# Second attention's energies and residual part in one product of 192 columns, with new orders of work

## What was changed

The energies and the residual part of a pair share their stationary rows `x1c`; both now come from one product whose moving operand `gr` holds the 128 columns of `g` and 64 columns of scaled `Wskip` plus identity. The result of two chunks goes to banks 1 and 2 (set 0), that of the other two to the second wide pair of banks (set 1); maxima, their scaling and exponentials go by set, and ScalarE copies the residual part to SBUF. In the loop, three FFN chunks stand ahead of the value sums, and the orders of PE, VectorE, ScalarE and GpSimd change as shown. The score maxima turn through another bank. In the start, weight loads wait for earlier loads, the latent mean takes one product after a VectorE sum, and VectorE clears `qst`.

```diff
-        xwk, xwq, wvbd, wsbd = [cross[:, k * P:(k + 1) * P] for k in range(4)]
+        xwk, xwq, wvbd = [cross[:, k * P:(k + 1) * P] for k in range(3)]
+        wskip = cross[:, 3 * P:3 * P + CD]
+        ident2 = cross[:, 3 * P + CD:4 * P]
...
+        def sets(k):
+
+            half = X if k == 0 else W[1]
+            return half[:].rearrange("p (b m) -> p b m", b=2)[:, :, 0:2 * SET].rearrange("p b (c m) -> p b c m", m=SET)
+
+        def chunks(k):
+
+            return (2, 3) if k == 0 else (0, 1)
...
             sp.dma_start(front[:], io["front"]).then_inc(s["ld_front"], 16)
+            sp.dma_start(xin[0][:], x_d[0:P, :]).then_inc(ld_x[0], 16)
+            sp.wait_ge(ld_t[0], 16)
+            sp.nop(nofuse=True)
...
                 p0_rstd(0, 0)
-                for u in range(2):
-                    nc.gpsimd.memset(qst[u][:].bitcast(mybir.dt.uint32), 0).then_inc(s["qst_zero"], 1)
                 p1_q(0, 0)
                 p1_values(0, 0)
...
-            def p4_exp(n, u, b):
-
-                act.wait_ge(s["nmx1"], done(n, u))
+            def p4_exp(n, u, k):
+
+                act.wait_ge(s[f"nmx1_{k}"], done(n, u))
                 if has(n, u, 1):
                     act.wait_ge(s["pT"], done(n, u, 1))
-                for c in range(DC):
-                    fin = nc.scalar.activation(ex[:, b, c * P:(c + 1) * P], W[1][:, b * 512 + c * P:b * 512 + (c + 1) * P], ACT.Exp,
-                                               bias=nmx1[:, b, c:c + 1], scale=float(CD) ** -0.5)
-                fin.then_inc(s[f"ex_{b}"], 1)
+                for b in range(2):
+                    for i, c in enumerate(chunks(k)):
+                        fin = nc.scalar.activation(ex[:, b, c * P:(c + 1) * P], sets(k)[:, b, i, 0:CM], ACT.Exp,
+                                                   bias=nmx1[:, b, c:c + 1], scale=float(CD) ** -0.5)
+                fin.then_inc(s[f"ex_{k}"], 1)
+
+            def p4_skip(n, u, k):
+
+                c0 = chunks(k)[0]
+                act.wait_ge(s[f"xa_{k}"], done(n, u))
+                if has(n, u, 1):
+                    act.wait_ge(s["x2T"], done(n, u, 1))
+                nc.scalar.copy(sk[:, c0:c0 + 2].rearrange("p c b s -> p b c s"), sets(k)[:, :, :, CM:SET]).then_inc(s[f"sk_{k}"], 1)
...
+                out_load()
                 p1_lat(0, 0)
-                ffn_load(0)
                 p1_lat(0, 1)
-                cross_load()
                 p1_qT(0, 0)
                 p1_c(0, 0)
+                act.wait_ge(q_out[0], 16)
+                act.nop(nofuse=True)
+                ffn_load(0)
+                cross_load()
...
             def step(r, n):
 
                 if n[1] is not None:
                     p1_lat(n[1], 1 - r)
+                if n[4] is not None:
+                    p3_center(n[4], r)
                 if n[4] is not None:
                     p4_gv(n[4], r)
                 if n[3] is not None:
...
                     p4_load(n[3], 1 - r)
                 if n[5] is not None:
                     p5_x2(n[5], 1 - r)
-                if n[3] is not None:
-                    p3_exp(n[3], 1 - r, 0)
                 if n[1] is not None:
                     p1_qT(n[1], 1 - r)
                 if n[1] is not None:
                     p1_c(n[1], 1 - r)
+                if n[4] is not None:
+                    p4_exp(n[4], r, 0)
+                    p4_skip(n[4], r, 0)
+                if n[3] is not None:
+                    p3_exp(n[3], 1 - r, 0)
                 if n[2] is not None:
                     p2_max(n[2], r)
                 if n[4] is not None:
-                    p4_exp(n[4], r, 0)
-                if n[4] is not None:
                     p4_exp(n[4], r, 1)
+                    p4_skip(n[4], r, 1)
                 if n[3] is not None:
                     p3_ctx(n[3], 1 - r)
                 if n[4] is not None:
                     p4_weights(n[4], r)
-                if n[3] is not None:
-                    p3_center(n[3], 1 - r)
...
+                nc.vector.tensor_reduce(wsum[:], wlat.rearrange("p c k -> p k c"), AX_X, ALU.add).then_inc(s["wsum"], 1)
...
             def p4_max(n, u):
 
-                dve.wait_ge(s["xa"], done(n, u))
-                if has(n, u, 1):
-                    dve.wait_ge(s["nmx1"], done(n, u, 1))
-                nc.vector.tensor_reduce(mx1[:].rearrange("p b c -> p (b c)"), W[1][:].rearrange("p (c m) -> p c m", m=CM),
-                                        AX_X, ALU.max).then_inc(s["mx1"], 1)
+                for k in range(2):
+                    c0 = chunks(k)[0]
+                    dve.wait_ge(s[f"xa_{k}"], done(n, u))
+                    if has(n, u, 1):
+                        dve.wait_ge(s[f"nmx1_{k}"], done(n, u, 1))
+                    nc.vector.tensor_reduce(mx1[:, :, c0:c0 + 2], sets(k)[:, :, :, 0:CM], AX_X, ALU.max).then_inc(s[f"mx1_{k}"], 1)
 
             def p4_rmat(n, u):
 
...
                 if not has(n, u, 1):
                     dve.wait_ge(s["ld_cross"], 16)
                 if has(n, u, 1):
-                    dve.wait_ge(s["skip"], done(n, u, 1))
-                nc.vector.scalar_tensor_tensor(rmat[:], wsbd, rs2[u][:], identf[:], ALU.mult, ALU.add).then_inc(s["rmat"], 1)
+                    dve.wait_ge(s["xa_1"], done(n, u, 1))
+                nc.vector.scalar_tensor_tensor(gr[:, CM:SET], wskip, rs2[u][:], ident2, ALU.mult, ALU.add).then_inc(s["rmat"], 1)
...
+                dve.wait_ge(s["sk_0"], done(n, u))
+                dve.wait_ge(s["sk_1"], done(n, u))
                 if has(n, u, 2):
                     dve.wait_ge(s["ffn"], done(n, u, 2))
-                nc.vector.tensor_tensor(x2T[u][:].rearrange("p c t -> p (c t)"), M[1][:],
+                nc.vector.tensor_tensor(x2T[u][:].rearrange("p c t -> p (c t)"), sk[:].rearrange("p c b k -> p (c b k)"),
...
+                    nc.vector.memset(qst[u][:].bitcast(mybir.dt.uint32), 0).then_inc(s["qst_zero"], 1)
...
                     p5_y_halves(n[5], 1 - r)
                 elif n[5] is not None:
                     p5_y(n[5], 1 - r)
-                if n[4] is not None and not final(n[4], r):
-                    p4_rmat(n[4], r)
+                if n[1] is not None:
+                    p2_max(n[1], 1 - r, 1)
                 if n[3] is not None:
                     p3_x1(n[3], 1 - r)
-                if n[1] is not None:
-                    p2_max(n[1], 1 - r, 1)
                 if n[4] is not None and not final(n[4], r):
                     p4_x2(n[4], r)
+                if n[3] is not None:
+                    p4_rmat(n[3], 1 - r)
...
-                for c in range(DC):
-                    ins = mm(M[1][:, 0:32], mean512[:], wlat[:, c], start=(c == 0), stop=(c == DC - 1))
-                ins.then_inc(s["mean_ps"], 1)
+                pe.wait_ge(s["wsum"], 1)
+                mm(M[1][:, 0:32], mean512[:], wsum[:], start=True, stop=True).then_inc(s["mean_ps"], 1)
...
+                pe.wait_ge(s["v"], done(n, u))
                 pe.wait_ge(s["g"], done(n, u))
+                pe.wait_ge(s["rmat"], done(n, u))
                 pe.wait_ge(s["x1c"], done(n, u))
-                for c in range(DC):
-                    for b in range(2):
-                        rows = slice(64 * b, 64 * b + 64)
-                        col = b * 512 + c * P
-                        ins = mm(W[1][:, col:col + P], x1c[u][rows, c * P:(c + 1) * P], g[rows, :], start=True, stop=True)
-                ins.then_inc(s["xa"], 1)
-
-            def p4_turn(n, u, b):
+                for k in range(2):
+                    for i, c in enumerate(chunks(k)):
+                        for b in range(2):
+                            rows = slice(64 * b, 64 * b + 64)
+                            ins = mm(sets(k)[:, b, i, :], x1c[u][rows, c * P:(c + 1) * P], gr[rows, :], start=True, stop=True)
+                    ins.then_inc(s[f"xa_{k}"], 1)
+
+            def p4_turn(n, u, k):
 
                 if not has(n, u, 1):
                     pe.wait_ge(s["mx0_0"], done(n, u, -2))
...
                     pe.wait_ge(s["e0_0"], done(n, u, -1))
                 else:
                     pe.wait_ge(s["pvn"], done(n, u, 1))
-                pe.wait_ge(s[f"ex_{b}"], done(n, u))
-                for c in range(DC):
-                    ins = tr(W[0][:, b * 512 + c * P:b * 512 + (c + 1) * P], ex[:, b, c * P:(c + 1) * P], identf[:])
-                if b == 1:
+                pe.wait_ge(s[f"ex_{k}"], done(n, u))
+                for b in range(2):
+                    for c in chunks(k):
+                        ins = tr(W[0][:, b * 512 + c * P:b * 512 + (c + 1) * P], ex[:, b, c * P:(c + 1) * P], identf[:])
+                if k == 1:
                     ins.then_inc(s["pT"], 1)
-                elif final(n, u):
-                    ins.then_inc(s["pT_first"], 1)
-
-            def p4_skip(n, u):
-
-                if not last(n, u):
-                    pe.wait_ge(s["ctx_lo"], done(n, u, -1))
-                else:
```

(100 more changed lines are left out.)

57 lines of the change are left out of this document (25 added, 32 removed).

## What the kernel has to compute

```python
x = x + attn(layernorm(x))          # 32 heads of 4 latents, V and output product folded
x = x + xattn(layernorm(x), ctx)    # per batch, up = layernorm(x): (64, 512), ctx: (64, 128)
x = x + ffn(layernorm(x))           # W, bias and 8 LoRA pairs

def xattn(up, ctx):
    q, k, v = Wq @ up, Wk @ ctx, Wv @ ctx
    energy = q.T @ k / sqrt(64)             # 512 x 128
    x = softmax(energy, axis=-1) @ v.T      # 512 x 64
    return Wskip @ up + x.T
```

## The kernel as it stood

| | before |
|---|---|
| median of 3 runs | 291.77 us |
| profiled execution's own time | 291.19 us |
| its span in the trace | 289.4 us |
| TensorE matmul busy | 263.5 us (91%) |
| VectorE / ScalarE / GpSimd busy | 191.4 / 145.1 / 122.7 us |
| TensorE busy in 100 to 226 us | 122.1 of 126 us |
| from one output product (L1231) to the next, 131.22 to 146.64 | 15.42 us |
| TensorE busy in 0 to 15, 15 to 30, 30 to 45, 45 to 60 us | 10.7, 10.7, 13.0, 11.9 us |
| mean granted TensorE clock | 0.988 (0.77 in 15 to 30 us) |

### Its profile

How to read it: one execution, slowest core, us unless ns; L and a number is a source line. 1 busy time by engine, 2 the same in 40 slices (tenths; PEclk the granted TensorE clock), 3 DMA queues, 4 the chain that set the end, 5 groups by cost and what they waited for, 6 DMA issues and landing times.

```text
span 289.4 us, 7772 instructions
## 1 busy us (share of the span) xinstructions
PE 263.5 (91%) x2534; PEld 159.0 (55%) x2534; DVE 191.4 (66%) x409; ACT 145.1 (50%) x350; POOL 122.7 (42%) x326
## 2 busy tenths in 40 slices
PE   6759888799999999999999999999999999989796
PEld 5324554565647474646464656556474746454554
DVE  2637636685959596777777686959595957646543
ACT  1114355664655646555637273656546465554350
POOL 2742442352635445362727171726354443422122
PEclk9995999999999999999999999999999999999999
DMA  7875622304243342525151514133332222010002
GB/s 252 310 243 116 181 72 47 136 25 143 76 105 113 75 143 52 168 44 165 37 178 26 164 48 154 48 103 112 97 118 61 84 58 87 8 48 0 36 2 72
DMA packets 30599, 29.02 MB, mean 100 GB/s; under 512 B 17040, under 2 KB 19472, under 8 KB 30576
## 3 DMA queue, kind: packets, MB, share of 16 engines
q1 hardware_dynamic: 26336, 24.00, 27.9%
q10 hardware_dynamic: 4240, 4.72, 4.8%
HBM read 22.55 MB, written 6.16 MB: 99 GB/s over the span
## 4 chain that ended last, share of the span: by engine, by line
PE 61%; DVE 20%; issue 8%; ACT 7%; DMA 1%; POOL 1%; DVEq 1%; ACTq 0%; POOLq 0%
PE bank L1315 19%; DVE mx L869 8%; PE bank L1231 6%; PE bank L1200 6%; PE wide L1184 3%; DVE x L901 3%; PE wide L1265 3%; DVE st L903 3%; PE bank L1207 2%; PE bank L1221 2%; PE bank L1080 2%; PE wide L1252 2%; PE wide L1294 2%; ACT p L631 2%; PE bank L1279 2%
## 5 line engine op out<-in xcount | busy, mean ns | idle before, releaser
L1315 PE MATMUL bank<-weff,x2T 128*128 128x512 f32 x120 | 61.3, 613 | 0.8 <-ACT x2s L690 0.8
L393 POOL TENSOR_TENSOR ve<-mv,epsc 128x1 f32<-128x1 f32 x48 | 9.2, 192 | 98.3 <-DVE mv L908 93.5
L631 ACT ACTIVATE p<-wide,zero 128x1024 f32<-128x1024 f32 x32 | 35.9, 1123 | 16.0 <-PE wide L1184 16.0
L869 DVE TENSOR_REDUCE mx<-wide 128x16 f32<-128x1024 f32 x32 | 38.9, 1220 | 3.2 <-PE wide L1157 3.0
L659 ACT ACTIVATE ex<-wide,nmx 128x128 f32<-128x128 f32 x128 | 34.5, 376 | 1.6 <-POOL nmx L469 1.5
L669 ACT ACTIVATE x1c<-x,nmean 128x512 f32<-128x512 f32 x16 | 11.6, 722 | 44.7 <-POOL nmean L462 44.7
L1315 PEld LDWEIGHTS bank<-weff,x2T 128*128 128x128 f32 x120 | 19.3, 190 | 20.3 <-issue 18.9
L395 POOL TENSOR_TENSOR rs<-ve,mhalf 128x1 f32<-128x1 f32 x48 | 26.4, 551 | 3.8
L901 DVE TENSOR_TENSOR x<-bank,x0b 128x512 f32<-128x512 f32 x16 | 11.1, 692 | 24.3 <-PE bank L1231 24.3
L484 POOL TENSOR_TENSOR x2b<-x2s,fbias 128x512 f32<-128x512 f32 x16 | 20.4, 1277 | 6.2 <-ACT x2s L690 6.2
L915 DVE TENSOR_REDUCE mx<-wide 128x8 f32<-128x1024 f32 x16 | 19.6, 1224 | 5.3 <-PE wide L1252 5.2
(11 more groups left out here) (141 smaller groups left out, 486.6 us busy)
## 6 DMA issues: line engine op xcount, KB each, us to landing
qst<-q_scr SPq DMA_DIRECT2D x96, 48.0 KB
x0b<-in_x SPq DMA_DIRECT2D x16, 256.0 KB, 3.2
xT<-in_x_turned SPq DMA_DIRECT2D x15, 256.0 KB, 3.0
xin<-in_x SPq DMA_DIRECT2D x15, 256.0 KB, 2.9
out_y<-y SPq DMA_DIRECT2D x15, 256.0 KB, 2.0
q_scr<-qpart SPq DMA_DIRECT2D x16, 96.0 KB, 2.0
wo<-in_L_attn_Wo ACTq DMA_DIRECT2D x1, 1024.0 KB, 7.4
fw<-in_L_ffn_W ACTq DMA_DIRECT2D x2, 512.0 KB, 4.2
```

Of the source, the lines that this page charges most:

```text
L631: nc.scalar.activation(p0[:, cols], W[k][:], ACT.Exp, bias=zero[:], scale=float(LAT) ** -0.5).then_inc(s[f"e0_{k}"], 1)
L869: nc.vector.tensor_reduce(mx0[u][:, :, half], W[k][:].rearrange("p (b h c) -> p b h c", b=2, c=S), AX_X, ALU.max)\
L1315: ins = mm(M[3][:, 0:D], x2T[u][:, c, :], weff[:, c], start=(c == 0), stop=(c == DC - 1))
```

## Timing with the edit

Run time went up by 14.7%.

| | before | after |
|---|---|---|
| median of 4 runs | 291.65 us | 335.88 us (331.96 to 343.72) |
| ratio, 95% interval | | 1.147 (1.141 to 1.153) |
| profiled execution, its span | 291.19, 289.4 us | 331.96, 329.7 us |
| TensorE busy | 263.5 us (91%) | 262.9 us (80%) |
| mean granted TensorE clock | 0.988 | 0.952 |

One run of the changed kernel and two of the last experiment, at lower granted clocks (0.910, 0.934, 0.930) and longer times, are left out of the ratios, and out of the time given for that experiment. The five stretches of the span add up to the loss of 40 us; 25.6 of it lie in twelve steps of the loop, 8.4 in the step before them. TensorE is busy for as long as before; it waits more.

The account below looks back on a forecast made before the run. Took full TensorE and an equally long chain from output product to energies as the bound. 291.8 + 8 (loop) - 3 (start) - about 1 (end) = 296, taken as 295 us; 288 to 300 in 8 cases of 10.

Parts of the forecast that it names:

- Removed work becomes a wait: Before the second attention's energies: 1.43 us of TensorE work taken away should return as a wait of about 1.3 us.
- Merged product, at most 1.74 us: At the energies: products of 192 columns take at most 1.74 us instead of 1.16, an estimated 0.45 to 0.58 more.
- Second group of turns ahead of the context turns, 0.55 us per step: Behind the energies: the second turns (0.66 us) now run before the context turns, an estimated 0.55 us in the way.
- A step of +0.65 us: Each loop step: 0.5 + 0.55 - 0.25 - 0.15 = +0.65 us, about 12 times, +8 us in all.
- 0.25 for a wait: In the loop, before the scores: a wait of 0.23 us goes, counted as -0.25 us per step.
- 0.15 for a copy ahead of the energies: In the chain before the energies: a latent copy leaves ScalarE's part, an estimated 0.15 us less per step.
- The start, a gain of 3: Kernel start: held-back weight loads, fewer mean products and clearing off GpSimd gain 5 us, of which 2 are lost.
- The loss where the first energies stand without filler: In the start, at the first energies: 2 us of the estimated 5 us gain are lost.

Follow-up runs that it names:

- the last experiment: Changed kernel with loop orders and third FFN chunk put back, and three of set 0's four exponentials left out from the third pair on: 318.4 us.

## Looking back

### Why the prediction had the direction and missed the size

The forecast was 295 us, 288 to 300; the kernel took 335.88, against 291.65 before.

**The main cause.** The loop is bound by one cycle: output product, residual sum and its statistics, one score exponential, energies, value sums, context, output product. Its length rose from 15.32 to 17.46 us in twelve steps, 25.6 of the span's 40 us. Of a mean step before the change, 6.43 us lie between output product and energies, 3.88 between energies and value sums, 5.01 from there to the next output product; after it 6.78, 5.49 and 5.19. The runs show two parts.

First, the next pair's score products were put ahead of the output product, where their transfers have not yet landed: TensorE idles about 0.9 us there (`[0.92 <-issue]`, `[0.96 <-DMA qst<-q_scr]`), and VectorE takes the scores' maxima before the residual sum. The kernel of before with only these orders, the context turns moved along with them, took 308.85 us instead of 292.74, and its stretch from sums to output product 6.1 us in most steps instead of 5.0. The changed kernel with the scores and maxima behind the output product and sum again took 326.44.

Second, ScalarE has more to do between energies and value sums. The merged product keeps half of its result in two banks, one of which the sums write, and by the kernel's own semaphores the sums wait until that half is read: four exponentials (1.15 us) and a copy (0.40), together 1.26 us from 159.84 to 161.10. ScalarE's order also puts them in front of the first attention's exponential, for which the sums wait as well; no run tells the bank from the order. With the orders above and the third FFN chunk put back where they were, the changed kernel took 327.96 us, and most of its steps, with 6.4, 5.6 and 5.0 us in the three stretches, are longer than before in the middle one alone. With three of those four exponentials left out as well, the middle stretch was 4.8 us, the kernel took 318.4 us and its mean step 16.31 instead of 17.13 us.

**Removed work becomes a wait: right.** The prediction read that the energies start 0.05 us after an exponential, and that the 1.43 us of TensorE work taken from in front of them would come back as a wait of about 1.3. A wait of 1.58 us stands there, or one of 1.54 just before it. Four products whose result nobody reads, about as long as the removed one and in its place, left the changed kernel no slower (329.67 us).

**Merged product, at most 1.74 us: right as TensorE's own time.** It takes 1.50 us, 0.34 more than the energies alone; 0.45 to 0.58 was estimated.

**Second group of turns ahead of the context turns, 0.55 us per step: wrong.** With that order put back too, after the scores and maxima, the step stayed at 16.7 us. The context turns begin 3.5 us after the sums in either order, when VectorE's context is ready (a wait of 0.50 us with the order of before); the second turns only filled that wait.

**A step of +0.65 us: the failed step.** The sum added 0.5 us for the merged product and 0.55 for the turns and took off 0.25 for a wait and 0.15 for a copy ahead of the energies. The step came to +2.14: +1.79 behind the energies where 0.8 was counted, +0.35 ahead of them where -0.15 was. Stretches at a lower granted clock are a part: two of the twelve steps take 18.77 and 19.12 us, the others about 17.2. Behind the energies the sum counted TensorE's own work and did not follow two releases: when the score transfers land (from the queries at 159.82, the queue waits for the maxima `mx0T`, then issues for 2.34 us), and when ScalarE is done with what it must do ahead of the sums. The third FFN chunk in front of the sums had no term; it fills 0.96 us of the second wait, and moved back it leaves an idle time of 1.05. Ahead of the energies there was no term for the residual part's new place in SBUF. In eight of the twelve steps GpSimd's short operation on the mean, for which the centring waits, took 0.70 us instead of 0.19 beside VectorE's sum of two SBUF tiles, and the energies came 6.8 to 7.0 us after the output product; in the other four, without that, 6.4 us as before.

**The start, a gain of 3: wrong.** The transfers of the first scores did issue 3.5 us earlier, but the products on them began only 1.1 us earlier, and the weight loads that had been held back went out beside them. To the second output product the kernel is 1.8 us behind. The loss where the first energies stand without filler was put at 2 us; the step there, from the second to the third output product, is 8.4 us longer. In it the waits in front of the turns and value products, 1.69, 0.68 and 0.76 us, are followed by a stretch at a granted clock of 0.55 (62 to 69 us). This step took 25.0 to 25.8 us in all six kernels with the merged product and 17.75 us in the kernel of before with the new loop orders, so its loss is not that of those orders. No run took the start itself apart, so its shares rest on the traces alone.

**What stays open.** With the orders back and three exponentials gone most steps are still 0.9 us above those of before (16.2 against 15.4), all of it between energies and sums (4.8 against 3.9 us), with 0.34 from the longer product. There the change also put the turns of the queries ahead of the next scores on TensorE, and two copies of the queries ahead of the first attention's exponential on ScalarE: 0.6 us, which stood behind it before. No run put these back, so how the second part is shared between the merged product and this order is not shown.

### What to carry to other kernels

Where two engines' chains are equally long, as here, work taken from one of them can come back as a wait (1.43 us became 1.58); look up which release ends last at each point of the cycle before counting work. A product that is merged to save matrix time also ties its result to a bank: ask who needs this bank next, and what must now end before that. A piece moved forward as filler is only filler if its own inputs have landed by then; here a transfer that ended in time behind the output product was 0.9 us late in front of it.

### What the runs showed of the hardware

The last sum of the second attention (`x2T`) took 0.69 us in each of 16 records before, with one input in PSUM. In the changed kernel both inputs lie in SBUF, and 4 of 16 records take 1.81 to 1.82 us, each where GpSimd's residual add begins at the same moment:

```profile
171.59 1.82 DVE L985 TENSOR_TENSOR x2T<-sk,pvn 128x512 f32<-128x512 f32 x1
```

```profile
171.59 1.27 POOL L431 TENSOR_TENSOR x0b<-x0b,cvec 128x512 f32<-128x512 f32 x1
```

The sum is then about as long as both after one another. In eight other steps of the loop the sum came first, and the short GpSimd operation that began within it (`nmean`) took 0.70 us instead of 0.19:

```profile
154.19 0.69 DVE L985 TENSOR_TENSOR x2T<-sk,pvn 128x512 f32<-128x512 f32 x1
```

```profile
154.23 0.70 POOL L485 TENSOR_TENSOR nmean<-mv,minus 128x1 f32<-128x1 f32 x1
```

The Trainium skill, "SBUF — State Buffer", section "SBUF: two separate sides", says that VectorE with two SBUF inputs and a GpSimd operation that reads SBUF share a port pair under an exclusive lock, and that the later one blocks for the whole instruction; the trace agrees in both orders, with 1.82 against 0.69 us and 0.70 against 0.19. In the steps with the long sum the wait of 1.54 us before the FFN input's turning replaces the one before the energies.

Part of the loss is clock. In the changed kernel TensorE was busy for 1.11 of the 3 us from 84 to 87, and the granted clock was at its lower level, 0.50 of 2.4 GHz, from 87 to 90 (columns: stretch, its length, busy time of PE, PEld, DVE, ACT, POOL with instructions, PEclk, DMA share, GB/s):

```profile
84.00:87.00 3.00, 1.11 (x20) 0.75 (x14) 2.93 (x6) 2.47 (x5) 2.42 (x4) 0.94 0.08 25
87.00:90.00 3.00, 3.00 (x21) 2.56 (x22) 1.30 (x3) 0.26 (x1) 0.85 (x4) 0.50 0.00 0
```

```profile
103.00:106.00 3.00, 1.15 (x10) 0.92 (x12) 2.93 (x6) 2.70 (x5) 2.39 (x4) 1.00 0.08 22
106.00:109.00 3.00, 3.00 (x24) 1.90 (x21) 2.49 (x6) 1.58 (x7) 1.57 (x7) 1.00 0.04 8
```

One step later nearly the same idling (busy 1.15 of 3 us) was followed by 1.00, the upper level. The Trainium skill, "TensorE: Matmul & The Clock Gate", section "What's actually happening", says that the lower clock is the default and activity lifts it; the fall after 1.11 us of work in 3 agrees, and the second fence shows that nearly equal waits need not have equal results. The changed kernel with four more products in each step had a mean granted clock of 0.957 to 0.974 in its six runs, without them 0.910 to 0.952 in four.
